# Loops written out, and the work between two half heads of attention moved to other engines

**Trace summary.** How to read it: one execution, slowest core, us unless ns; L and a number is a source line. 1 busy time by engine, 2 the same in 40 slices (tenths; PEclk the granted TensorE clock), 3 DMA queues, 4 the chain that set the end, 5 groups by cost and what they waited for, 6 DMA issues and landing times. The chain is left out here.

```text
span 3760.2 us, 77817 instructions
## 1 busy us (share of the span) xinstructions
PE 3472.7 (92%) x22853; PEld 1321.2 (35%) x22880; DVE 3393.0 (90%) x5278; ACT 2582.1 (69%) x4673; POOL 606.2 (16%) x436
## 2 busy tenths in 40 slices
PE   6688887885999999999999999999999999999988
PEld 3122222440233333333333333333333333333334
DVE  5899998785999999999999999999999999999616
ACT  5444443470488887888788788878878887878844
POOL 2689897071000000000000000000000000000020
PEclk9899999995799999999999999999999999999999
DMA  1000000152101001010101101010100101010011
GB/s 60 1 1 1 0 0 0 55 119 40 26 3 29 15 18 29 3 28 3 29 6 28 29 3 28 3 29 3 29 27 6 29 3 29 3 29 5 3 54 45
DMA packets 49398, 80.10 MB, mean 21 GB/s; under 512 B 12400, under 2 KB 39536, under 8 KB 44912
## 3 DMA queue, kind: packets, MB, share of 16 engines
q1 hardware_dynamic: 48496, 73.99, 8.3%
q10 hardware_dynamic: 512, 1.05, 0.2%
HBM read 53.37 MB, written 21.23 MB: 20 GB/s over the span
## 5 line engine op out<-in xcount | busy, mean ns | idle before, releaser
L1450 DVE TENSOR_REDUCE part_max<-max_scores 128x1 f32<-128x512 f32 x4096 | 2545.4, 684 | 111.1 <-PE max_scores L1260 45.0
L1423 ACT ACTIVATE prob<-scores 128x512 f32<-128x512 f32 x4096 | 2115.8, 603 | 621.6 <-PE scores L1296 619.3
L1296 PE MATMUL scores<-q_rows,k_rows 64*128 64x512 bf16 x4096 | 1283.5, 382 | 0.0
L1303 PE MATMUL scores<-q_rows,k_rows 35*128 35x512 bf16 x4096 | 1233.9, 380 | 0.0
L1340 PE MATMUL acc<-prob,v_ones 128*32 128x512 f32 x8192 | 1095.8, 607 | 0.0
L1260 PE MATMUL max_scores<-k_twin,q_twin 64*128 64x512 bf16 x2048 | 801.3, 391 | 56.3 <-DMA k_twin<-qk_parts 49.7
L1263 PE MATMUL max_scores<-k_rows,q_rows 64*128 64x512 bf16 x2048 | 801.9, 392 | 32.0 <-issue 18.8
L1263 PEld LDWEIGHTS max_scores<-k_rows,q_rows 64*128 64x128 bf16 x2048 | 189.8, 93 | 929.0 <-DVE part_max L1450 855.7
L1296 PEld LDWEIGHTS scores<-q_rows,k_rows 64*128 64x128 bf16 x4096 | 381.7, 93 | 294.4 <-PE scores L1303 24.0
L1303 PEld LDWEIGHTS scores<-q_rows,k_rows 35*128 35x128 bf16 x4096 | 378.3, 94 | 187.2 <-ACT prob L1423 38.8
L1192 POOL COPY v_ones<-v_all 128x512 f32 (+1 forms) x16 | 9.7, 609 | 2436.3 <-PE acc L1340 2436.2
(11 more groups left out here) (121 smaller groups left out, 1420.3 us busy)
## 6 DMA issues: line engine op xcount, KB each, us to landing
qk_parts<-roped_parts SPq DMA_DIRECT2D x64, 192.0 KB, 2.9
q_rows<-qk_parts SPq DMA_DIRECT2D x192, 64.0 KB
k_rows<-qk_parts SPq DMA_DIRECT2D x180, 64.0 KB
q_twin<-qk_parts SPq DMA_DIRECT2D x128, 64.0 KB
x_res<-in_x SPq DMA_DIRECT2D x4, 1024.0 KB, 9.0
rope_trig<-in_trig SPq DMA_DIRECT2D x4, 1024.0 KB, 9.3
att_t<-acc_sb SPq DMA_DIRECT2D x128, 32.0 KB
att_all<-att_t SPq DMA_DIRECT2D x8, 512.0 KB, 9.0
```

The costliest lines, as they stand in the source:

```text
L1296: return nc.tensor.matmul(sc[:, n % SB, :], k_rows[0:LANE, par, kt * P:(kt + 1) * P], q_rows[0:LANE, par, q0:q0 + CH], start=(j == 1), sto ...
L1303: return nc.tensor.matmul(sc[:, n % SB, :], k_rows[LANE:KM, par, kt * P:(kt + 1) * P], q_rows[LANE:KM, par, q0:q0 + CH], start=(j != 1), s ...
L1423: nc.scalar.activation(prob[:, t % PBUF, j * CH:(j + 1) * CH], sc[:, n % SB, :], ACT.Exp, scale=SCALE).then_inc(exp_done, 1)
L1450: nc.vector.tensor_reduce(part_max[:, t, c:c + 1], mx[:, unit_bank(h, half, u), :], AXX, ALU.max).then_inc(dve_read, 1)
```

**Old kernel.**

| what | before |
|---|---|
| median of the executions | 3761.28 us |
| the profiled execution's own time | 3761.9 us |
| its span in the profile | 3760.2 us |
| TensorE busy | 3472.7 us (92%) |
| VectorE busy | 3393.0 us (90%) |
| ScalarE busy | 2582.1 us (69%) |
| Pool busy | 606.2 us (16%) |
| stretch 1300 to 3300 us (attention): TensorE, VectorE, ScalarE, Pool busy | 1966.8, 1937.2, 1598.8, 7.3 us |
| stretch 0 to 990 us: TensorE, VectorE, ScalarE, Pool busy | 762.8, 839.9, 419.7, 574.5 us |
| granted TensorE clock, mean over the span | 0.964 of full speed |

**Task.**

```python
x = x + attn_a(layernorm(x))   # scan over time: state = state * A_bar + x * B_bar; y = state . C
x = x + ffn(layernorm(x))      # sqrt((x @ cos(theta + noise))**2 + (x @ sin(phi + noise))**2)
x = x + attn_b(layernorm(x))
x = x + ffn(layernorm(x))

def attn_b(x):                 # S = 4096, D = 256, HEADS = 16, D_K = 16
    q, k, v = split_heads(x @ Wq + bq), split_heads(x @ Wk + bk), split_heads(x @ Wv + bv)
    q, k = rope(q), rope(k)
    scores = einsum('bhqd,bhkd->bhqk', q, k) / sqrt(D_K)
    probs = softmax(scores, axis=-1)
    out = einsum('bhqk,bhkd->bhqd', probs, v)
    return merge_heads(out) @ Wo + bo
```

**Patch.**

`Fori` loops are replaced by Python loops, so that every instruction stands in the program once for each time it runs, and each semaphore is waited for against a constant; `wait_apart`, which followed a wait with a semaphore increment, goes. In attention the negated row maximum stays on VectorE, after the first unit of the following half head; its split into three parts runs on Pool, and the turned part is copied by ScalarE after its exponentials of step 29. The turn stands at unit 7 instead of 6. The scores, the accumulator and the maxima share one PSUM tensor, of which the first half head's maxima use eight banks in two groups of four, one reduction over each group. The rows in DRAM are laid out so that a slot of 16 rows is one transfer instead of two, and head 0's rows are loaded in two parts, with two semaphores.

```diff
 LEAD = 19
-TURN_AT = 6
+TURN_AT = 7
 SLOTS = MAXU + 1
-ACT_CHUNKS = ()
-FIRST_ACT_CHUNKS = ()
-FOLD = 32
-FOLDS = (CH // FOLD).bit_length() - 2
-COPIES = 4
...
 def ends_apart(eng, n, body):
 
     body(0, True, False)
-    with eng.Fori(1, n - 1) as i:
+    for i in range(1, n - 1):
         body(i, False, False)
     body(n - 1, False, True)
-
-
-def wait_apart(eng, sem, value, passed):
-
-    eng.wait_ge(sem, value)
-    eng.sem_inc(passed, 1)
...
-                    wait_apart(dve, stats_step, q + 1, passed)
+                    dve.wait_ge(stats_step, q + 1)
...
-                with sp.Fori(0, NC) as i:
+                for i in range(0, NC):
...
-                                mem.qk_parts[a, :, s, h * HP:(h + 1) * HP, bass.ts(i, CH)].rearrange("s p t -> p s t"),
+                                mem.qk_parts[a, :, h * HP:(h + 1) * HP, s, bass.ts(i, CH)].rearrange("s p t -> p s t"),
...
-        part_max = sb("part_max", [P, QT, NC + 2 * FOLD], F32)
+        part_max = sb("part_max", [P, 2, QT, NC], F32)
...
+        banks = ctx.enter_context(nc.psum_tensor("att_banks", [P, 8, CH], F32))
+        sc, acc, mx = banks[:, 0:SB, :], banks[:, SB, :], banks[:, SB + 1:SB + 1 + MB, :]
...
+        LOAD = 16 * 2 * (len(Q_SLOTS) + len(Q_TWIN))
+        FIRST_LOAD = 16 * 4 * len(Q_TWIN)
+        REST_LOAD = 16 * (2 * len(Q_TWIN) + 2 * (len(Q_SLOTS) - len(Q_TWIN)))
+        WIDE = 4
+        TURN_STEP = (MAXU + TURN_AT - LEAD) // 4
...
+        def wide_banks(g):
+
+            return banks[:, g % 2 * WIDE:(g % 2 + 1) * WIDE, :]
...
+                if n >= skip:
+                    r = base + n * DK
+                    eng.dma_start(rows[r:r + DK, h % 2, cols],
+                                  mem.qk_parts[which, part, h * (DK // 2):(h + 1) * (DK // 2), :, cols].rearrange(
+                                      "r s t -> (r s) t")).then_inc(done, 16)
...
+                now, then = slice(0, QH), slice(QH, S)
+                load_rows(sp, q_rows, 0, 0, Q_TWIN, 0, first_loaded, cols=now)
+                load_rows(sp, q_twin, LANE, 0, Q_TWIN, 0, first_loaded, cols=now)
+                load_rows(sp, q_rows, 0, 0, Q_TWIN, 0, rest_loaded, cols=then)
+                load_rows(sp, q_twin, LANE, 0, Q_TWIN, 0, rest_loaded, cols=then)
+                load_rows(sp, q_rows, 0, 0, Q_SLOTS, 0, rest_loaded, skip=len(Q_TWIN))
+                move_max(0, 0)
+                for h in range(H):
+                    if h == 0:
+                        sp.wait_ge(first_ready, 1)
+                        load(1)
+                    elif h < H - 1:
+                        sp.wait_ge(s_low, h * (3 * STEPS))
+                        sp.wait_ge(s_high, h * STEPS)
+                        sp.wait_ge(even_ready, lane_ready(2 * h - 1, MAXU - 2))
+                        sp.wait_ge(odd_ready, lane_ready(2 * h - 1, MAXU - 1))
+                        load(h + 1)
+                    if h > 0:
                         store(h - 1, 1)
-                    move_max(h, 1, par)
+                    move_max(h, 1)
...
+                def split_max(b):
+
+                    cols = slice(b % 2 * QT, (b % 2 + 1) * QT)
+                    pool.wait_ge(low_ready, b + 1)
+                    if b >= 1:
+                        pool.wait_ge(turn_ready, b)
+                    nc.gpsimd.tensor_copy(neg_parts[:, 0, cols], neg_max[:]).then_inc(split_step, 1)
+                    pool.wait_ge(split_step, b * 3 + 1)
+                    nc.gpsimd.tensor_tensor(neg_rest[:], neg_max[:], neg_parts[:, 0, cols],
+                                            ALU.subtract).then_inc(split_step, 1)
+                    pool.wait_ge(split_step, b * 3 + 2)
+                    nc.gpsimd.tensor_copy(neg_parts[:, 1, cols], neg_rest[:]).then_inc(split_step, 1)
+                    pool.wait_ge(split_step, b * 3 + 3)
+                    nc.gpsimd.tensor_tensor(neg_parts[:, 2, cols], neg_rest[:], neg_parts[:, 1, cols],
+                                            ALU.subtract).then_inc(neg_ready, 1)
...
+                def max_unit(b, u):
+
+                    if u == 0 and b % 2 == 0:
+                        pe.wait_ge(rows_loaded, b // 2 * LOAD)
+                    bank_free(b, position(u))
+                    mm = max_product(mx[:, unit_bank(u), :], b // 2, b % 2 * QT + u // NC, u % NC)
+                    mm.then_inc(odd_ready if u % 2 else even_ready, 1)
+
+                def turn_max(b):
+
+                    if b == 2 * H - 1:
+                        pe.wait_ge(dve_read, units_done(b, MAXU - 1))
                     else:
-                        pe.wait_ge(dve_read, dves_done(h, half, u))
-
-                def max_unit(h, half, par, u):
-
-                    t, c = u // NC, u % NC
-                    if u == 0 and half == 0:
-                        pe.wait_ge(rows_loaded, (h + 1) * LOAD)
-                    bank_free(h, half, position(h, half, u))
-                    q0 = (half * QT + t) * P
-                    out = mx[:, unit_bank(h, half, u), :]
-                    if c % 2 == 0:
-                        nc.tensor.matmul(out, q_twin[LANE:P, par, q0:q0 + P], k_twin[LANE:P, par, c // 2, :],
-                                         start=True, stop=True).then_inc(even_ready, 1)
-                    else:
-                        nc.tensor.matmul(out, q_rows[0:LANE, par, q0:q0 + P], k_rows[0:LANE, par, c * CH:(c + 1) * CH],
-                                         start=True, stop=True).then_inc(odd_ready, 1)
-
-                def turn_max(h, half, nh, nhalf, last=False):
-
-                    if last:
-                        pe.wait_ge(dve_read, dves_done(h, half, MAXU - 1))
-                        pe.wait_ge(act_read, acts_done(h, half, MAXU - 1))
-                    else:
-                        bank_free(nh, nhalf, TURN_AT)
-                    pe.wait_ge(neg_ready, 2 * h + half + 1)
-                    nc.tensor.transpose(turned(last), neg_parts[:].rearrange("p s t -> p (s t)"),
+                        bank_free(b + 1, TURN_AT)
...
+                pe.wait_ge(first_loaded, FIRST_LOAD)
                 for u in range(MAXU):
-                    max_unit(0, 0, 0, u)
+                    g = u // WIDE
+                    if u % WIDE == 0 and g >= 2:
+                        pe.wait_ge(first_read, g - 1)
+                    max_product(wide_banks(g)[:, u % WIDE, :], 0, u // NC, u % NC).then_inc(first_ready, 1)
+                pe.wait_ge(rest_loaded, REST_LOAD)
+                pe.wait_ge(first_read, MAXU // WIDE)
                 for u in range(LEAD):
                     if u == TURN_AT:
-                        turn_max(0, 0, 0, 1)
-                    max_unit(0, 1, 0, u)
+                        turn_max(0)
...
+                def copy_turned(b):
+
+                    if b > 0:
+                        act.wait_ge(max_moved, b * (16 * NPART))
+                    act.wait_ge(turn_ready, b + 1)
+                    nc.scalar.activation(max_rows[:], turned(), ACT.Copy).then_inc(max_copied, 1)
...
+                    if kt == 1 and b > 0:
+                        copy_block(b - 1)
+                    if kt == TURN_STEP and b + 1 < 2 * H:
+                        copy_turned(b + 1)
+
+                load_rows(act, k_rows, 0, 1, K_TWIN, 0, first_loaded)
+                load_even_blocks(act, 0, first_loaded)
+                load_rows(act, k_rows, 0, 1, K_SLOTS, 0, rest_loaded, skip=len(K_TWIN))
+                copy_turned(0)
...
+                def max_units(b, first, end):
                     for u in range(first, end):
-                        if not by_act(h, half, u):
-                            t, c = u // NC, part_col(h, half, u)
-                            dve.wait_ge(even_ready if u % 2 == 0 else odd_ready, lane_ready(h, half, u))
-                            nc.vector.tensor_reduce(part_max[:, t, c:c + 1], mx[:, unit_bank(h, half, u), :], AXX,
-                                                    ALU.max).then_inc(dve_read, 1)
-
-                def split_max(h, half):
-
-                    b, cols = 2 * h + half, slice(half * QT, (half + 1) * QT)
-                    dve.wait_ge(dve_read, dves_done(h, half, MAXU - 1))
-                    dve.wait_ge(pool_read, acts_done(h, half, MAXU - 1))
-                    steps = Chain(dve, split_step, b * 4)
-                    steps.link(nc.vector.tensor_reduce(neg_max[:], part_max[:, :, 0:part_width(h, half)], AXX, ALU.max,
-                                                       negate=True))
-                    steps.link(nc.vector.tensor_copy(neg_parts[:, 0, cols], neg_max[:]))
-                    steps.link(nc.vector.tensor_tensor(neg_rest[:], neg_max[:], neg_parts[:, 0, cols], ALU.subtract))
-                    steps.link(nc.vector.tensor_copy(neg_parts[:, 1, cols], neg_rest[:]))
-                    nc.vector.tensor_tensor(neg_parts[:, 2, cols], neg_rest[:], neg_parts[:, 1, cols],
-                                            ALU.subtract).then_inc(neg_ready, 1)
-
```

(54 more changed lines are left out.)

**Forecast.** The prediction took VectorE's row maxima to pace attention between half heads. Its terms, -40, -38, -10, -25, -6 and -18, summed to 3761 - 137 = 3624 us; it predicted 3622 us, range 3585 to 3665.

**Outcome.** Change in run time: -3.4%.

| | before | after |
|---|---|---|
| median of the executions | 3763.24 us | 3634.11 us (3633.21 to 3637.51) |
| ratio after to before | | 0.9657, 95% interval 0.9641 to 0.9674 |
| span of the profiled execution | 3760.2 us | 3631.9 us |
| busy TensorE, VectorE | 3472.7, 3393.0 us | 3368.9, 3352.4 us |
| busy ScalarE, Pool | 2582.1, 606.2 us | 2581.9, 631.1 us |

The account below looks back on a forecast made before the run.

Parts of the forecast that it names:

- Seams: At the end of attention's half heads, moving VectorE's work away saves 1.3 us for each of 31: -40 us.
- Restarts and waits on register values: In attention, six restarts of TensorE's loop over two heads: -38 us; waits against constants, 3 to 4 ns a unit: -10.
- Start: At attention's start TensorE waits 49.7 us for the first rows; half the bytes asked for first: -25 us.
- First half head: In attention's first half head, 32 reductions over four banks at an estimated 2.2 us replace 128 single-bank ones: -6 us.
- Other stages: Outside attention, about fifteen loop restarts, mostly where another engine sets the pace: -18 us, the least certain term.
- the chain there is paced by VectorE's row maxima: In attention between half heads, VectorE's maxima set the pace at about 621 to 626 ns per unit.
- The feared case: Unrolled streams fetched too slowly, each of 4096 units losing over 35 ns: about 3775 us; chance of slower 0.02.

**Why the prediction came out right, and where its terms were off.**

The main cause of the measured outcome is that in attention TensorE and VectorE no longer stop at two kinds of places. These are the places where the loop over two heads starts again, and the seams between two half heads, where VectorE had other work than its maxima. With the loops written out and the seams left as they were, the kernel took 3709.15 us beside 3757.39 us before, and its 30 half heads between the second and the last negated maximum 49.3 us less. With the seam work given back to VectorE in its old order, the finished kernel took 3677.26 us, 43.2 us more than its 3634.11 us, and the same 30 half heads 41.8 us more. The two shares, 91.1 us together, are nearly all of the 92.5 us by which those half heads became shorter, out of 128.3 us of the span. The forecast was 3622 us (its terms give 3624) with a range of 3585 to 3665.

- Seams, forecast at 1.3 us for each of 31 half heads, 40 us in all. A half head with the old seam took 81.25 instead of 79.88 us, 1.37 us more, and all of them made 41.8 us by the traces and 43.2 us by the medians. Of 1.37 us the split is 0.83 us: with it alone put back on VectorE, a half head took 80.71 instead of 79.88 us. The other 0.54 us go with the copy, the place of the turn and the unit put ahead, which were not run one by one. Pool and ScalarE took the work over without holding up TensorE, which is busy for 2396.45 of 2396.5 us there: the split took Pool 1.06 us of the 3.7 us that six units leave it, and ScalarE's copy of 0.27 us went into idle time.
- Restarts and waits on register values, forecast at 38 and 10 us. Together they were 49.3 us. The six half heads with a restart took 87.7 us on average, the 22 others inside the loop 81.8 us, and straight code 81.25 us. So the restarts were 35 us and the rest of the loop 16 us, of which the written-out kernel loses some 2 us elsewhere. That the rest is the waits on register values is not shown, as the loop's other register work went with them. The forecast read the sum of the idle gaps rightly, but did not say what they were: at the first restart a standstill of TensorE of 3.83 us, and then some 6 us in which TensorE was granted the 1.2 GHz level and eight matmuls took 1.93 instead of 1.06 us.
- Start, forecast at 25 us from half the bytes. It brought 20.1 us, and the reason given was only the smaller half of it. With transfers of 8 rows instead of 16, and the same bytes asked for first, the wait for the first unit grew from 24.48 to 36.31 us; what else the change did there had cut it only from 44.5 to 36.3 us. The bytes asked for first were nearly halved (1280 of 2304 KB), but the rest of head 0's rows was queued right behind the first part, and the forecast counted those as if they were not there. That they shared the engines with the first part is argued from the queue and was not run by itself.
- First half head, forecast at 6 us. It was 6.2 us: 32 reductions in 70.42 us, 2.2 us each as estimated, against 128 units in 76.63 us. The 2.2 us was named without a row that it came from, so its fit is in part luck.
- Other stages, forecast at 18 us from some fifteen restarts. They gave 9.4 us: 6.4 us ahead of attention and 3.0 us behind it. This is the term that was most mis-sized, by a factor of two. The count of restarts was taken for a cost, though most of them, by the forecast's own words, lie where another engine sets the pace. One of these stages even became longer, the projections ahead of attention, by 3.4 us.
- The step that failed is that "the chain there is paced by VectorE's row maxima", said of attention between half heads. At the seams that is so, as giving work back to VectorE shows. Between them it is not: with each reduction reading 256 of 512 columns, VectorE was idle for 0.86 us of each step, and a half head still took 78.4 instead of 79.9 us. TensorE, busy for 2352.30 of 2352.60 us there, has the longer chain by a little: VectorE, which reads 128 units without a gap in 76.63 us, would need some 77 us by an estimate from that. A stop of VectorE at a seam is still paid by TensorE: with the old seam it stood idle for 0.38 us at a seam until VectorE had read a bank. That the number of banks, three, is the reason is argued, as it was not varied. The error did no harm to the sum, as no term was taken from a faster VectorE; that was luck of the change and not of the reasoning. Had it held, the kernel with cheaper maxima would have come in under 3500 us by the expectation on record; one execution took 3589.6 us.
- The feared case, instruction streams that are fetched too slowly once they are written out, did not come. The longest idle stretch of VectorE in 30 half heads of the finished kernel is 0.19 us, where it was over 4 us; from the second to the last negated maximum TensorE is busy for 2396.45 of 2396.5 us. The time given for that case was off too: 35 ns for each of 4096 units are 143 us, which on top of 3624 us makes 3767 and not 3775 us.

The terms forecast add up to 137 us and those measured to 128.3 us: the seams gave some 3 us more, the loops 1 us more, start and other stages 14 us less.

**What to carry to other kernels.**

Where two engines are nearly even in a pipeline with few buffers, work that one of them does between two rounds can be paid in full by both. Here four small instructions cost a half head 0.83 us more on VectorE than on Pool. Look for seams, and not only for the busiest row. A loop on the engines can cost more than its gap: here TensorE's clock was granted at 0.50 behind each of six gaps of 2.3 to 3.8 us, so read the granted clock there. Before forecasting what a shorter step on the busy engine brings, ask how long the step would be without that engine: halving the columns that VectorE read shortened a half head by 1.8% here.

**What the runs showed of the hardware that was not expected.**

The number of rows in a transfer counted for more than the bytes. With 8 rows in each transfer the DMA engines were busy for 0.53 of the time at 92 GB/s, with 16 rows for 0.86 at 140 GB/s, and the first unit came 11.8 us earlier.

The projection stage became longer when its loop was written out: from its first matmuls to its last VectorE instruction 107.2 us instead of 103.8 us, and 107.2 us as well when the loops alone were written out. The groups of VectorE in that stage, before and after, show where (line, operation, shapes, count, busy us, mean ns of one):

```profile
L924 DVE TENSOR_SCALAR ap_xn<-x_res,mean_var,rstd 128x256 f32 (+1 forms) x20 | 20.6, 1092 | 0.0
```

```profile
L913 DVE TENSOR_SCALAR ap_xn<-x_res,mean_var,rstd 128x256 f32<-128x256 f32 x20 | 23.8, 1250 | 0.0
```

Ahead of the stage, where Pool is idle, eight of these instructions took 2.68 us before and 2.67 us after, a third of a us each, with records of 0.41 us. In the stage Pool's instructions of some 1.2 us run beside them, and each took either 0.40 us or 1.24 to 1.38 us. In the kernel before, 4 of the 20 were short, in the kernel after 1 of 20; that is most of the difference of the means. The timelines of VectorE and Pool show where the others came from, one group of four before, then one after:

```profile
764.42 3.90 DVE L924 TENSOR_SCALAR ap_xn<-x_res,mean_var,rstd 128x256 f32 x4
764.53 1.30 POOL L897 TENSOR_TENSOR roped_rest<-roped,roped_parts 128x512 f32<-128x512 f32 x1 [0.19 <-ACT roped_parts L864]
```

```profile
754.62 4.97 DVE L913 TENSOR_SCALAR ap_xn<-x_res,mean_var,rstd 128x256 f32<-128x256 f32 x4
754.66 1.16 POOL L886 TENSOR_TENSOR roped_rest<-roped,roped_parts 128x512 f32<-128x512 f32 x1 [0.19 <-ACT roped_parts L853]
```

Before, the group begins 0.11 us ahead of Pool's instruction, and its first instruction takes 0.40 us; after, it begins 0.04 us ahead, and its first takes 1.34 us. One group inside the loop of the kernel before had four slow ones as well (5.00 us from 792.08 us on). So it is the timing against Pool, and not the written-out form as such, that goes with the longer time; no run varied that timing alone. The Trainium skill, page Trainium Architecture — The Big Picture, section What this means for kernel authors, states that VectorE and GpSimd (Pool) share a port pair as an exclusive lock. The threefold difference beside Pool agrees with that.

The seam behind the first half head gained nothing (83.9 us before, 83.8 us after), though the work was moved there too. VectorE now waits 0.55 us there for TensorE, which begins the next half head only when all eight banks have been read. But that seam set nothing in this half head anyway: with the work put back on VectorE it took 83.5 us. In both kernels VectorE soon waits for TensorE again, for 1.28 us at the longest.
